# First-layer bias on ScalarE, expert weights copied by SyncE, and the preparation reordered by batch

### Which function is being tuned?

```python
xn = layernorm(x)                                  # x: 2 x 2048 tokens, 128 channels
xm = xn * time_mix + shifted(xn) * (1 - time_mix)
k = exp(min(xm @ Wk.T, 60)); v = xm @ Wv.T; r = xm @ Wr.T
wkv, sum_k = decayed sums over time of k * v and k  # per channel: z = a * z + k
s = (sigmoid(r) * wkv / sum_k) @ Wo.T
top1 = argmax(xn @ Wg + bg)                        # one of 8 experts for each token
y = relu(xn @ W1[e] + b1[e]) @ W2[e] + b2[e]       # e = top1, hidden size 512
out = x + s * silu(y)
```

### What was edited?

**In the loop.** The bias product L943 is gone. ReLU is now four activations of 128 columns, each with the bias of its hidden channels as a per-partition pointer into `b1T`, picked by a register. `b1T` is b1 transposed, made once by a small TensorE transpose and a ScalarE copy in the preparation. The blocks of W1 are no longer copied by ScalarE: SyncE reads the expert from `etab` and issues an SBUF-to-SBUF DMA of 128 x 512 floats (256 KB) per slot into the same two buffers, from the third slot on once `layer1` of the slot two before has ended. `scale_k(0)` moves from ahead of the loop to behind its first ReLU.

**Up to the loop.** WARM_UP goes from 36 to 46. A Sqrt of a constant is asked for early, so the table is loaded then. `KVR` now runs k, v, r of batch 0 and then k, v, r of batch 1; the doubled keys and `wTk` are gone. The first two slots' rows are transposed between the last r products, and layer1(0) waits for all but the last of the 24 copies. Steps of VectorE, ScalarE and TensorE change places. On TensorE the transposes of the four weight matrices move from behind logits(3) to behind logits(6), and ranks(0) to behind transposes(6); on ScalarE mix_here(0) to (3) each move two or three copies forward; exp_keys(0) moves behind the first four r copies.

```diff
-WARM_UP = 36
+WARM_UP = 46
...
-        DOUBLED = range(NBB, NB)
-        KVR = ([(0, c) for c in range(NBB)] + [(1, c) for c in range(NBB)] + [(0, c) for c in DOUBLED] +
-               [(1, c) for c in range(NBB, NB)] + [(2, c) for c in range(NB)])
+        NCONST = 14
+
+        KVR = [(w, c) for b in range(BATCH) for w in range(3) for c in range(b * NBB, (b + 1) * NBB)]
...
+            sp.wait_ge(experts_ready, 1)
+            sp.wait_ge(ld_w1, 16)
+            for n in range(SLOTS):
+                e = sp.value_load(etab[0:1, n:n + 1], min_val=0, max_val=E - 1)
+                if n >= 2:
+                    sp.wait_ge(hid_ps, n - 1)
+                sp.dma_start(w1e[n % 2][:, :], w1[:, bass.ds(e, 1), :].rearrange("p o h -> p (o h)")
+                             ).then_inc(w1e_in[n % 2], 16)
...
-            pick_experts(0)
             dve.wait_ge(omt_ready, 1)
             mix_shifted(0)
             mix_shifted(1)
+            pick_experts(0)
+            mix_shifted(2)
             place_rows(0)
             rows_onehot(0)
-            mix_shifted(2)
             pick_experts(1)
             mix_shifted(3)
 
...
+            cap_keys(0)
             dve.wait_ge(inv_ps, 1)
...
+            mix_shifted(4)
             step.link(v.tensor_tensor(pad_f[:, 1, :], padrow[:, :], pad_f[:, 0, :], ALU.mult))
+            mix_shifted(5)
...
-            act.wait_ge(consts, NCONST)
+            act.wait_ge(eps_ready, 1)
+            s.activation(sqrt_eps[:, :], eps[:, :], ACT.Sqrt)
             deviation(0)
...
+            def relu(n):
+
+                e = act.value_load(etab[0:1, n:n + 1], min_val=0, max_val=E - 1)
+                act.wait_ge(hid_ps, n + 1)
+                for c in range(HC):
+                    cols = slice(c * P, (c + 1) * P)
+                    last = s.activation(hidT[n % 2][:, cols], psH[n % 2][:, cols], ACT.Relu,
+                                        bias=b1T[:, bass.ds(e * HC + c, 1)])
+                last.then_inc(hid_ready, 1)
...
-                if (t, c) == (1, NBB + 1):
+                if (t, c) == (2, NBB - 1):
...
-            copy_w1(0)
-            copy_w1(1)
-            act.wait_ge(kvr_ps, 3 * NB)
-            scale_k(0)
-            copy_xgT(0)
+            act.wait_ge(b1T_ready, 1)
             act.wait_ge(inv_ps, 1)
             act.wait_ge(xn_stored, 16 * BATCH)
             for n in range(SLOTS):
                 if n + 1 < SLOTS:
                     copy_xgT(n + 1)
                 relu(n)
-                if n + 2 < SLOTS:
-                    copy_w1(n + 2)
-                if 0 < n < NB:
+                if n < NB:
                     scale_k(n)
                 q, r = divmod(n - PROJECT_AFTER, PROJECT_EVERY)
...
-            def layer1(n, e):
-
-                t.matmul(psH[n % 2][:, :], bias_rows[:, 0, :],
-                         same_row[0:BK, bass.ds(e * HC, HC)].unsqueeze(2).to_broadcast([BK, HC, P]),
-                         start=True, stop=False)
+            def layer1(n):
+
                 pe.wait_ge(layer1_in, n + 1)
-                pe.wait_ge(w1e_in, n + 1)
+                pe.wait_ge(w1e_in[n % 2], 16 * (n // 2 + 1))
                 for c in range(HC):
                     cols = slice(c * P, (c + 1) * P)
                     last = t.matmul(psH[n % 2][:, cols], w1e[n % 2][:, cols], xgT[n % 2][:, :],
-                                    start=False, stop=c == HC - 1)
+                                    start=True, stop=True)
                 last.then_inc(hid_ps, 1)
 
             def layer2(n, e):
...
+            for m in range(3 * NBB, len(KVR)):
+                if m == len(KVR) - 3:
+                    transpose_rows(0)
+                if m == len(KVR) - 1:
+                    transpose_rows(1)
+                kvr(m)
             pe.wait_ge(experts_ready, 1)
             pe.wait_ge(bias_ready, 1)
             pe.wait_ge(same_row_ready, 1)
             pe.wait_ge(ld_w2, 16)
-            pe.wait_ge(kvr_out, 3 * NB)
-            transpose_rows(0)
             picked = expert(0)
             for n in range(SLOTS):
-                if n + 1 < SLOTS:
+                if n and n + 1 < SLOTS:
                     transpose_rows(n + 1)
-                layer1(n, picked)
+                if n < 2:
+                    pe.wait_ge(kvr_out, 3 * NB - 1 + n)
+                layer1(n)
                 if n:
                     layer2(n - 1, before)
                 before = picked
```

More of the change, by code:

```diff
@@ L124, in mixture_kernel @@
         eps = sb("eps", [P, 1])
+        sqrt_eps = sb("sqrt_eps", [P, 1])
         keep = sb("keep", [P, NB])
@@ L245, in mixture_kernel @@
         layer1_in = sem("layer1_in")
-        w1e_in = sem("w1e_in")
+        w1e_in = [sem(f"w1e_in{m}") for m in range(2)]
+        b1T_ps = sem("b1T_ps")
+        b1T_ready = sem("b1T_ready")
         hid_ps = sem("hid_ps")
@@ L495, in mix_shifted @@
                                        op0=ALU.mult, op1=ALU.add).then_inc(xm_ready, 1)
+            while with_stats[0] < HALF - TPB:
+                stats_tile()
+            dve.wait_ge(ld_small, 16 * 2)
+            v.tensor_scalar(omt[:, :], tmix[:, :], -1.0, 1.0, ALU.mult, ALU.add).then_inc(omt_ready, 1)
             while with_stats[0] < HALF:
@@ L718, in _ @@
             deviation(1)
+            act.wait_ge(ld_small, 16 * 2)
+            mix_here(0)
             copy_xnT(2)
+            mix_here(1)
             copy_xnT(3)
@@ L745, in exp_keys, with scale_k, copy_xgT, silu_y @@
                 s.activation(kT[:, half], kT[:, half], ACT.Exp).then_inc(k_ready, 1)
+            def scale_k(q):
+                here = slice(q * BLK, (q + 1) * BLK)
+                act.wait_ge(k_ready, q // NBB + 1)
+                act.wait_ge(act_step, 2)
+                s.activation(kef[:, here], kT[:, here], ACT.Copy, bias=K_EPS, scale=ef[:, 0:1]
+                             ).then_inc(kef_ready, 1)
+            def copy_xgT(n):
+                act.wait_ge(xgT_ps, n + 1)
+                s.copy(xgT[n % 2][:, :], psXg[n % 2][:, 0:P]).then_inc(layer1_in, 1)
+            def relu(n):
[6 more added lines that the diff above has]
+                last.then_inc(hid_ready, 1)
+            def silu_y(n):
+                act.wait_ge(y_ps, n + 1)
+                if n >= RING:
+                    act.wait_ge(scattered[n % RING], 16 * (n // RING))
+                s.activation(gout[n % RING][:, :], psYe[n % 2][:, 0:P], ACT.Silu).then_inc(g_ready, 1)
+            def copy_s(q):
+                act.wait_ge(s_ps, q + 1)
+                s.copy(s_sb[:, q * TPB:(q + 1) * TPB, :], psS[:, :].rearrange("p (n d) -> p n d", d=P)
+                       ).then_inc(s_ready, 1)
             for m, (t, c) in enumerate(KVR):
@@ L903, in _ @@
             logits(3)
+            transposes(4)
+            logits_by_token(0)
+            transposes(5)
+            logits(4)
+            transposes(6)
+            logits(5)
+            ranks(0)
+            transposes(7)
+            logits(6)
             pe.wait_ge(ld_proj, 16 * 4)
@@ L923, in _ @@
             ranks(1)
-            for m in range(3, 10):
+            for m in range(3, 3 * NBB):
                 kvr(m)
@@ L931, in _ @@
             last.then_inc(inv_ps, 1)
-            for m in range(10, len(KVR)):
-                kvr(m)
             def transpose_rows(n):
```

95 lines of the change are left out of this document (23 added, 72 removed).

### What does the profiler show before the change?

One profiled execution on the slowest core, in us unless ns is written; L12 is line 12 of the kernel. 1 busy time (PEld: TensorE's weight loads), 2 busy tenths in 40 slices (PEclk: granted clock), 3 DMA queues, 4 the chain that ended last, 5 costly groups with the idle time before them and its releaser, 6 DMA issues.

```text
span 188.0 us, 3367 instructions
## 1 busy us (share of the span) xinstructions
PE 149.3 (79%) x996; PEld 117.6 (63%) x996; DVE 118.8 (63%) x217; ACT 109.0 (58%) x237; POOL 109.3 (58%) x162
## 2 busy tenths in 40 slices
PE   7938966899965959999999999999999999900000
PEld 2415532344421439999999999999999999900000
DVE  1668268999934029999999999999910000000793
ACT  2044748772499467998867585858576767300000
POOL 6976992000883042588877788777878778771000
PEclk9996999999998796999999999999999999995555
DMA  4954999600111001021111111111112122113997
GB/s 109 283 126 142 383 290 327 202 0 0 28 47 37 0 14 31 14 58 35 50 47 42 58 36 51 45 42 53 41 51 59 56 41 60 56 42 95 298 317 210
DMA packets 22799, 18.23 MB, mean 97 GB/s; under 512 B 2472, under 2 KB 19488, under 8 KB 22784
## 3 DMA queue, kind: packets, MB, share of 16 engines
q1 hardware_dynamic: 19712, 12.91, 23.6%
q0 software_dynamic: 2496, 5.12, 10.1%
q10 hardware_dynamic: 576, 0.01, 0.2%
HBM read 11.27 MB, written 6.75 MB: 96 GB/s over the span
## 4 chain that ended last, share of the span: by engine, by line
PE 60%; DVE 14%; ACT 8%; DMA 7%; issue 4%; POOL 3%; SPq 1%; POOLq 1%; ACTq 1%; DVEq 0%
PE ps L963 19%; PE ps L950 19%; PE ps L943 5%; PE ps L892 4%; PE ps L974 4%; DMA x_sb<-in_L_attn_x 3%; DMA kT<-g_rows 2%; PE ps L939 2%; ACT kT L745 2%; DVE kT L658 2%; DVE kT L663 2%; PE ps L841 2%; POOL g_rows L416 2%; PE ps L850 1%; DVE xmT L493 1%
## 5 line engine op out<-in xcount | busy, mean ns | idle before, releaser
L409 POOL DMA_INDIRECT xg<-xn_rows,gidx x39 | 47.2, 1209 | 39.0 <-DVE gidx L586 17.8
L416 POOL DMA_INDIRECT g_rows<-gout,sidx x39 | 38.5, 987 | 16.3 <-issue 9.4
L963 PE MATMUL ps<-w,ohhi_hidif 128*128 x312 | 43.5, 283 | 0.0
L950 PEld LDWEIGHTS ps<-xgT,w1e 128*128 128x128 f32 x312 | 41.7, 195 | 2.7 <-ACT xgT L777 1.1
L950 PE MATMUL ps<-xgT,w1e 128*128 128x128 f32 x312 | 42.1, 279 | 0.7 <-ACT xgT L777 0.7
L963 PEld LDWEIGHTS ps<-w,ohhi_hidif 128*128 128x128 f32 x312 | 38.4, 194 | 0.5
L782 ACT ACTIVATE ohhi_hidif<-ps 128x512 f32<-128x512 f32 x39 | 23.5, 602 | 19.9 <-PE ps L950 19.9
L658 DVE TENSOR_TENSOR kT<-kT,xn_sb 128x512 f32<-128x512 f32 x8 | 5.5, 687 | 38.1 <-DMA kT<-g_rows 38.0
L772 ACT COPY w1e<-w 128x512 f32 x39 | 24.2, 621 | 1.8 <-issue 0.6
L892 PE MATMUL ps<-xmT,wT 128*128 128x512 f32 x40 | 20.0, 646 | 5.4 <-ACT rT L753 2.2
L892 PEld LDWEIGHTS ps<-xmT,wT 128*128 128x128 f32 x40 | 7.9, 207 | 16.0 <-issue 7.6
(11 more groups left out here) (153 smaller groups left out, 223.4 us busy)
## 6 DMA issues: line engine op xcount, KB each, us to landing
x_sb<-in_L_attn_x SPq DMA_DIRECT2D x8, 256.0 KB, 5.7
w<-in_L_ffn_W SPq DMA_DIRECT2D x1, 2048.0 KB, 9.4
xn_rows<-xn_sb SPq DMA_DIRECT2D x2, 1024.0 KB, 13.0
kT<-g_rows SPq DMA_DIRECT2D x8, 256.0 KB, 5.0
out_x<-kT SPq DMA_DIRECT2D x8, 256.0 KB, 3.1
xg<-xn_rows,gidx POOLq DMA_INDIRECT x39, 2.9
g_rows<-gout,sidx POOLq DMA_INDIRECT x39
wnat<-in_L_attn_Wk SPq DMA_DIRECT2D x1, 64.0 KB, 4.1
```

What stands on the lines that cost most here:

```text
L409: g.indirect_dma_start(xg[j][:, :], None, xn_rows, bass.IndirectOffsetOnAxis(gidx[:, s:s + 1], 0)).then_inc(gathered[j], 16)
L416: g.indirect_dma_start(g_rows, bass.IndirectOffsetOnAxis(sidx[:, s:s + 1], 0), gout[j][:, :], None).then_inc(scattered[j], 16)
L950: last = t.matmul(psH[n % 2][:, cols], w1e[n % 2][:, cols], xgT[n % 2][:, :], start=False, stop=c == HC - 1)
L963: last = t.matmul(psYe[n % 2][:, 0:P], hidT[n % 2][:, cols], w2[:, bass.ds(e * HC + c, 1), :].rearrange("p o d -> p (o d)"), start=False, ...
```

### What were the times without the change?

| | |
|---|---|
| median of 3 runs | 189.5 us (188.57 to 189.81) |
| the profiled execution | 189.84 us, of it 188.0 us from the first to the last instruction |
| TensorE busy | 149.3 us (79%) |
| VectorE busy | 118.8 us (63%) |
| GpSimd busy | 109.3 us (58%) |
| ScalarE busy | 109.0 us (58%) |
| mean granted TensorE clock | 0.923 of full |

### Did it help?

New time over old: 0.9653, so faster.

The changed kernel takes 181.82 us (median of 4 runs, 181.31 to 183.41) beside 189.03 us (187.77 to 189.81) for the kernel before on the same chip: the ratio is 0.9653, with the 95% interval 0.9603 to 0.9702. The forecast was 181.3. The profiled execution took 181.47 us, with a span of 179.7.

The account below looks back on a forecast made before the run. GpSimd's indirect DMAs from the first scatter on were taken as the bound. 189.84 - 8.8 (3.6 + 2.4 + 2.8, earlier first scatter) + 0.5 (loop) = 181.5, forecast as 181.3 for the median; range 179 to 184, wider 177.5 to 187.

Parts of the forecast that it names:

- The bound: From the first scatter on, GpSimd's indirect DMAs set the end, 93.39 us to the last scatter's end, whatever TensorE does.
- the loop gains too: Rival: GpSimd's rows hide slack, so TensorE's 8.6 us in the loop count too, about 173 us; chance 0.06.
- Part 1: Preparation up to the inverse-map product: gain 3.6 us, bounds 2 and 4.5.
- Part 2: Inverse map to the last sigmoid: 18.3 us instead of 20.7, gain 2.4, bounds 0 and 4.
- the walk: Inverse map to last sigmoid, step by step: keys at 51, values 54.6, sigmoids to 60.9, 18.3 us in all.
- Part 3: Last sigmoid to first scatter: earlier first hidden product, less longer ReLU and later scale_k(0), gain 2.8 us, bounds 1.5 and 3.8.
- Now SyncE has placed both blocks long before: Before the first hidden product: with early row transposes, layer1(0) starts 0.7 before the last sigmoid ends, 3.1 us better.
- Part 4: The loop: dropping 8.6 us of bias products brings nothing; more scatter phase beside VectorE's attention, loss 0.5 us.
- The copies' rival: In the loop, SyncE's weight copies set the pace, 3.05 us a slot, about 200 us; chance 0.09.
- The clock's rival: In the loop, TensorE's waits drop its clock; held for a third of the slots, about 185.5 us; chance 0.05.

Follow-up runs that it names:

- the dead product: Changed kernel with a thrown-away product of the bias product's size put ahead of each hidden product: 185.09 us, ratio of the medians 0.970.
- the serial kernel: Changed kernel with SyncE fetching each slot's weight block only after the hidden product one slot before, not two: 243.69 us, one run.

### Why was the prediction right?

**The bound** was read rightly: GpSimd's indirect DMAs from the first scatter on. The gather buffers show it for both kernels, and the loop part alone shows the other half of it, that 8.6 us of TensorE in the loop bring nothing to its length. The rival "the loop gains too" is out.

**Part 1**, forecast 3.6, measured 2.95. The clock after the warm-up was full, as put down (1.00 from 14.70 to 18.20), and GpSimd began to normalise at 13.31, 0.2 sooner and not 1.28, as the row on the decay series had said. `pick_experts(1)` came at 30.03, forecast 29.9. So 0.1 of the missing 0.65 was lost by then, and the rest between there and the map product. Of the 2.95 the ten warm-up products bring about 1: without them the map product comes at 43.23.

**Part 2**, forecast 2.4, measured 3.0. From the start of the map product to the end of the last sigmoid it is 17.02 to 17.03 us in all five profiles with this preparation in which the clock did not fall, and 18.69 to 18.73 in the five with attention in which it fell. So a fall costs 1.7; the 2 us put down for it were 0.3 too many, and the walk without it (18.3 - 2 = 16.3 from the end of the product, measured 17.03 - 0.98 = 16.05) another 0.3. The count of what the old order had behind the map was wrong: the listing of before has 16 groups of 0.86 there, two of them second halves, and not 18 with four. No term of the sum uses it.

**Part 3**, forecast 2.8, measured 3.7, and by the steps that the prediction named. From the end of the last sigmoid to the first scatter it is 9.8 us before and 6.12 in the changed kernel (6.14 in the one with 36 warm-up products). With SyncE's copies and four pieces, but without the early row transposes, it is 7.3; with the early transposes, but copies on ScalarE, it is 7.37 with one ReLU and 8.84 with four pieces. So "Now SyncE has placed both blocks long before" carries 2.7 us. That the first scatter moves by only 1.0 when the copies go back to ScalarE comes from the clock, which did not fall in those runs. The first four ReLU pieces took 1.14, where 1.3 was taken; by the Trainium skill (ScalarE: Activation LUTs, What ACT_TABLE_LOAD costs) an estimated 1.27; the trace lies just below both.

**Part 4**, forecast a loss of 0.5, measured 1.67. This is the term that was mis-sized most, for its size. I took gathers at 1.35 beside VectorE and 0.97 without, for 1.3 gathers more. That much came true: the last window of 9 us with attention beside it has an excess of 1.16 instead of 0.71, 0.45 more. The other 1.2 us lie in the second and third window, 2.02 and 1.48 where the kernel before has 1.16 twice, and the prediction had no term for them. In the changed kernel the mean gather beside attention is 1107 ns and the scatter 1280, and from 88.84 on the lengthening comes once in 8.85 us, VectorE's time for one block: scatters of 2.02 at 88.84, 97.69 and 106.54. In the kernel before it was spread on three gathers a block (1.27, 1.40, 1.39). Both ways, once in step, three slots take one block's 8.85 us, 2.95 a slot, 0.4 above the 2.57 of a slot without attention. What differs is how long it takes to get there, and in some profiles (the dead product, 14 buffers with the late decay series) the two never fall into this step. The excess was 7.7 to 12.2 us over the twelve profiles with attention whose copies were not serial, 61 to 67 DMAs each, and 7.7 to 12.1 over those with 67. Over 4 us with hardly a change in GpSimd's work: that is the real width of this prediction's loop term.

**The copies' rival** would have needed a landing of 4 us on the mean. The typical one is 2.3. **The clock's rival** did not come in the changed kernel: TensorE waits for rows again and again from 113 us on, and the clock stays full up to 136.7 and is 0.92 from 137 to 163. It is real all the same in the serial kernel, where 35 hidden products wait, 1.6 us on the mean, and where the window 76.7 to 136.7 has a clock of 0.89. The sum was thus 8.8 - 0.5 = 8.3 against 9.6 - 1.7 + 0.3 = 8.3 in the spans: the bound and the path were read rightly, but that the forecast hit within 0.5 us is luck, two errors of about 1 us against each other.

### What stays open

Whether the clock falls at 45 to 50 us is not explained. It fell in the changed kernel, its copy, and the runs with the dead product, 14 buffers (both) and no attention (0.66 to 0.73), and not in the serial kernel, whose instructions on TensorE are the same up to there, nor with the copies on ScalarE or with 36 warm-up products (1.00). The DMA engines were busy 0.42 to 0.47 of that window in the six with a fall, two of SyncE's copies among their work, and 0.13 to 0.29 in the four with 46 warm-up products and no fall; but with 36 it was 0.40 without a fall, so the traffic alone does not decide it. If SyncE's copies do bring on the fall, their 2.7 us in part 3 are paid for with 1.7 in part 2; no run separates this. Which operation of VectorE lengthens GpSimd's rows, and what decides whether the two fall into step, was not separated either; only the whole attention was taken out.

### What carries over to other kernels?

Look for an engine whose rows follow each other at a constant small gap put to "issue": it can set the end while the chain of waits names another that is busy all the time. Then ask what lets its series start, and work on that; here the preparation alone was worth 3.3%, and 8.6 us of products less shortened the loop by nothing. When such a series is the bound, a cheap gain is to move some of its members ahead of the start, here by six more buffers, about 3.5%. And when a step is tested by undoing it, compare the stretch that it acts on as well as the end: here a clock that did not fall once the step was undone hid 1.7 of the 2.7 us that the copies are worth.

### What did the runs show of the hardware?

- An indirect DMA of 128 rows occupies GpSimd for 0.97 to 1.00 us with 0.30 between two, with the DMA engines busy 16% of the time or 45%. Beside VectorE's attention it takes up to 2.02; over 67 of them 7.7 to 12.1 us more in sum, against 0.5 without.
- GpSimd's series and VectorE's blocks can fall into step: one block of 8.85 us, three gathers and three scatters, with an excess of 1.15 us, in the kernel before and in the changed one. Out of step it is 1.3 to 2.0 in 9 us, throughout in the run with the dead product.
- A 256 KB copy from SBUF to SBUF issued by SyncE lands 2.3 us after its issue in the median, up to 4.4, and from the end of one product to the start of the next that needs it 2.54 us pass.
- Four activations of 128 columns with a bias pointer take 1.14 us in a row ahead of the loop's first Silu (1.25 at 70.68), one of 512 columns without pointer 0.60.
- The same TensorE instructions met a clock fall at 45 to 50 us in some kernels' executions and not in others, worth 1.7 us each time (18.7 and 17.03 from map product to last sigmoid); a term of that size can't be read from one profile.
